# Conv planes kept with rows of 57, so that each tap reads one contiguous run

## The diff under test

The planes XN and HL get rows of 57 elements: 56 pixels and one zero, which is the right border of one row and the left border of the next. X1, the products, the weights and the hidden tiles get the same rows, so a block is 456 elements (WIDE) and not 448. Each tap of each block is then one contiguous run of 456, at an offset; the convolution is not clipped at edges, its taps go in plain order, and the middle tap's product on DVE is one operation over both halves and not two. The residual is written packed, in rows of 56, over X1 for the store, and POOL waits for one more store. W2D moves to spare space of X1. The core of the diff (other sizes of 448 become 456 likewise):

```diff
+WP = W + 1
+WIDE = ROWS * WP
+FLAT = HP * WP + 4
...
-        X1 = sb("X1", [P, 2, KT, PIX])
-        XN = sb("XN", [P, KT, HP, HP])
-        HL = sb("HL", [P, 2, HP, KT, HP], F16)
-        PROD = sb("PROD", [P, RING, KT, BLK])
-        T = sb("T", [P, 2, BLK], F16)
-        WH = sb("WH", [TPT * WROWS, 2, BLK], F16)
-        WZ = sb("WZ", [TPT * WROWS, 2, WT, BLK], F16)
+        X1 = sb("X1", [P, 2, KT, NB * WIDE])
+        XN = sb("XN", [P, KT, FLAT])
+        HL = sb("HL", [P, 2, KT, FLAT], F16)
+        PROD = sb("PROD", [P, RING, KT, WIDE])
+        T = sb("T", [P, 2, WIDE], F16)
+        WH = sb("WH", [TPT * WROWS, 2, WIDE], F16)
+        WZ = sb("WZ", [TPT * WROWS, 2, WT, WIDE], F16)
         CW = sb("CW", [P, 2, KT, TAPS, KT * P], F16)
-        XS = sb("XS", [P, 2, KT, BLK], F16)
+        XS = sb("XS", [P, 2, KT, WIDE], F16)
...
-        def rows_of(j):
-            return slice(1 + ROWS * j, 1 + ROWS * (j + 1))
+            return PS[:, SCR:SCR + KT, 0:WIDE] if g < NB else PS[:, CONV:CONV + KT, 0:WIDE]
 
         def cols_of(j):
             return slice(BLK * j, BLK * (j + 1))
 
-        def grid(ap):
-            return ap.rearrange("p (r c) -> p r c", c=W)
+        def wide_of(j):
+            return slice(WIDE * j, WIDE * (j + 1))
+
+        def inner(j):
+
+            return slice(WP * (1 + ROWS * j) + 1, WP * (1 + ROWS * (j + 1)) + 1)
+
+        def tap_of(j, k):
+            di, dj = divmod(k, 3)
+            start = WP * (ROWS * j + di) + dj
+            return slice(start, start + WIDE)
+
+        def pixels(ap):
+
+            return ap.rearrange("p t (r c) -> p t r c", c=WP)[:, :, :, 0:W]
+
+        def pixels_of_one(ap):
+            return ap.rearrange("p (r c) -> p r c", c=WP)[:, :, 0:W]
+
+        def rows4(ap):
+            return ap.rearrange("p t (r c) -> p t r c", c=W)
 
...
-            eng.tensor_tensor(XS[:, 1, :, :].rearrange("p t (r c) -> p t r c", c=W), XN[:, :, rows_of(b), 1:1 + W],
-                              XS[:, 0, :, :].rearrange("p t (r c) -> p t r c", c=W), ALU.subtract).then_inc(xl_ready, 1)
+            eng.tensor_tensor(XS[:, 1, :, :], XN[:, :, inner(b)], XS[:, 0, :, :], ALU.subtract).then_inc(xl_ready, 1)
 
...
+                        pool.wait_ge(stored[min(j + 1, NB - 1)], (n - 1) * 16)
...
-                di, dj = divmod(k, 3)
-                shifted = XN[:, :, ROWS * j + di:ROWS * j + di + ROWS, dj:dj + W]
-                weights = grid(PS[:, BCAST + (parity + j + k) % 2, 0:BLK])
+                shifted = XN[:, :, tap_of(j, k)]
+                weights = PS[:, BCAST + (parity + j + k) % 2, 0:WIDE]
+                both = weights.rearrange("p (t s) -> p t s", t=1).to_broadcast([P, KT, WIDE])
                 if k == TAPS - 1 and early(g):
                     dst = LAST
                 elif k == TAPS - 1:
-                    dst = PS[:, SCR:SCR + KT, 0:BLK]
+                    dst = PS[:, SCR:SCR + KT, 0:WIDE]
                 else:
                     dst = PROD[:, k % RING, :, :]
-                dst = dst.rearrange("p t (r c) -> p t r c", c=W)
                 if k == TAPS // 2:
 
-                    for t in range(KT):
-                        ins = dve.scalar_tensor_tensor(out=dst[:, t], in0=weights, scalar=BACK[:, parity, 0:1],
-                                                       in1=shifted[:, t], op0=ALU.add, op1=ALU.mult)
+                    ins = dve.scalar_tensor_tensor(out=dst, in0=both, scalar=BACK[:, parity, 0:1], in1=shifted,
+                                                   op0=ALU.add, op1=ALU.mult)
                 else:
-                    both = weights.rearrange("p (t r) c -> p t r c", t=1).to_broadcast([P, KT, ROWS, W])
                     ins = dve.tensor_tensor(dst, both, shifted, ALU.mult)
...
                 for t in range(KT):
-                    ins = dve.scalar_tensor_tensor(out=HL[:, 1, rows_of(b), t, 1:1 + W], in0=HL[:, 0, rows_of(b), t, 1:1 + W],
-                                                   scalar=-LOSCALE, in1=grid(PS[:, SCR + t, 0:BLK]), op0=ALU.mult, op1=ALU.add)
+                    ins = dve.scalar_tensor_tensor(out=pixels_of_one(HL[:, 1, t, inner(b)]),
+                                                   in0=pixels_of_one(HL[:, 0, t, inner(b)]), scalar=-LOSCALE,
+                                                   in1=pixels_of_one(PS[:, SCR + t, 0:WIDE]), op0=ALU.mult, op1=ALU.add)
                 ins.then_inc(low_ready, 1)
 
             def residual(n, parity, b, t):
 
                 dve.wait_ge(conv_done, (n * NB + b) * KT + t + 1)
-                o = X1[:, parity, t, cols_of(b)]
-                dve.scalar_tensor_tensor(out=o, in0=PS[:, CONV + t, 0:BLK], scalar=CSC[:, t:t + 1], in1=o,
-                                         op0=ALU.mult, op1=ALU.add).then_inc(final_done, 1)
+                packed = X1[:, parity, t, cols_of(b)].rearrange("p (r c) -> p r c", c=W)
+                dve.scalar_tensor_tensor(out=packed, in0=pixels_of_one(PS[:, CONV + t, 0:WIDE]), scalar=CSC[:, t:t + 1],
+                                         in1=pixels_of_one(X1[:, parity, t, wide_of(b)]), op0=ALU.mult, op1=ALU.add
+                                         ).then_inc(final_done, 1)
 
...
-            MIDDLE = TAPS // 2
-            tile_order = [(t, k, h) for t in range(KT) for k in range(TAPS) if k != MIDDLE for h in range(2)]
-            tile_order = [(0, MIDDLE, 0), (0, MIDDLE, 1)] + tile_order + [(KT - 1, MIDDLE, 0), (KT - 1, MIDDLE, 1)]
+            tile_order = [(t, k, h) for t in range(KT) for k in range(TAPS) for h in range(2)]
             conv_order = [(o, t, k, h) for o in range(KT) for t, k, h in tile_order]
...
-                    di, dj = divmod(k, 3)
-                    r0 = 1 if b == 0 and di == 0 else 0
-                    r1 = ROWS - 1 if b == NB - 1 and di == 2 else ROWS
-                    c0, c1 = (1 if dj == 0 else 0), (W - 1 if dj == 2 else W)
-                    ins = pe.matmul(grid(PS[:, CONV + o, 0:BLK])[:, r0:r1, c0:c1], CW[:, h, t, k, P * o:P * (o + 1)],
-                                    HL[:, h, ROWS * b + di + r0:ROWS * b + di + r1, t, dj + c0:dj + c1],
+                    ins = pe.matmul(PS[:, CONV + o, 0:WIDE], CW[:, h, t, k, P * o:P * (o + 1)], HL[:, h, t, tap_of(b, k)],
                                     start=first, stop=last)
```

More of the change, by code:

```diff
@@ L101, in program @@
         X = sb("X", [P, 2, KT, PIX])
-        X1 = sb("X1", [P, 2, KT, PIX])
-        XN = sb("XN", [P, KT, HP, HP])
-        HL = sb("HL", [P, 2, HP, KT, HP], F16)
-        PROD = sb("PROD", [P, RING, KT, BLK])
-        T = sb("T", [P, 2, BLK], F16)
-        WH = sb("WH", [TPT * WROWS, 2, BLK], F16)
-        WZ = sb("WZ", [TPT * WROWS, 2, WT, BLK], F16)
+        X1 = sb("X1", [P, 2, KT, NB * WIDE])
[5 more added lines that the diff above has]
+        WZ = sb("WZ", [TPT * WROWS, 2, WT, WIDE], F16)
         CW = sb("CW", [P, 2, KT, TAPS, KT * P], F16)
-        XS = sb("XS", [P, 2, KT, BLK], F16)
+        XS = sb("XS", [P, 2, KT, WIDE], F16)
         W1 = sb("W1", [P, 2, KT, 2 * MID], F16)
         W2F = sb("W2F", [P, TAPS * WROWS])
-        W2D = sb("W2D", [P, TAPS * WROWS])
         W2 = sb("W2", [P, 2, TAPS * WROWS], F16)
@@ L141, in program @@
         HID, WTILE, BCAST, SCR, CONV = 0, 1, 2, 4, 6
-        STAT = slice(BLK, BLK + 2)
+        STAT = slice(WIDE, WIDE + 2)
         x_loaded = [sem(f"x_loaded{t}") for t in range(KT)]
@@ L192, in program @@
         IDENT = spare[:, KT * TAPS * KT * P:KT * TAPS * KT * P + P]
-        LAST = spare[:, KT * TAPS * KT * P + P:KT * TAPS * KT * P + P + KT * BLK].rearrange("p (t s) -> p t s", t=KT)
-        W1F = spare[:, KT * TAPS * KT * P + P + KT * BLK:][:, 0:KT * 2 * MID].rearrange("p (t m) -> p t m", t=KT)
+        LAST = spare[:, KT * TAPS * KT * P + P:KT * TAPS * KT * P + P + KT * WIDE].rearrange("p (t s) -> p t s", t=KT)
+        W1F = spare[:, KT * TAPS * KT * P + P + KT * WIDE:][:, 0:KT * 2 * MID].rearrange("p (t m) -> p t m", t=KT)
+        W2D = spare[:, KT * TAPS * KT * P + P + KT * WIDE + KT * 2 * MID:][:, 0:TAPS * WROWS]
         TENSOR_TAPS = (0, 2, 4, 6)
@@ L209, in sum_banks @@
         def sum_banks(g):
-            return PS[:, SCR:SCR + KT, 0:BLK] if g < NB else PS[:, CONV:CONV + KT, 0:BLK]
-        def rows_of(j):
-            return slice(1 + ROWS * j, 1 + ROWS * (j + 1))
+            return PS[:, SCR:SCR + KT, 0:WIDE] if g < NB else PS[:, CONV:CONV + KT, 0:WIDE]
         def cols_of(j):
             return slice(BLK * j, BLK * (j + 1))
-        def grid(ap):
-            return ap.rearrange("p (r c) -> p r c", c=W)
+        def wide_of(j):
[12 more added lines that the diff above has]
+            return ap.rearrange("p t (r c) -> p t r c", c=W)
         def conv_block(im, j):
@@ L295, in _ @@
         def _(pool):
-            pool.memset(XN[:, :, :, :], 0.0).then_inc(border_ready, 1)
-            pool.memset(HL[:, :, :, :, :].rearrange("p h r t c -> p (h r t c)").bitcast(F32), 0.0).then_inc(border_ready, 1)
```

(48 more changed lines are left out.)

## The computation

```python
x = gn(x0)                                            # groups of 8 channels
t = relu(bn(einsum('bchw,oc->bohw', x, w1)))          # 256 -> 64 channels
weight = einsum('bchw,oc->bohw', t, w2) + b2          # 64 -> 16 groups * 9 taps
patches = stack([pad(x)[:, :, i:i+H, j:j+W] for i in range(3) for j in range(3)])
x1 = x0 + (weight * patches).sum(taps)                # weight shared by 16 channels
bin_w = mean(abs(w), axis=(1, 2, 3)) * sign(w)        # 256 x 256 x 3 x 3
out = x1 + conv3x3(gn(x1), bin_w, padding=1)
```

## Where the time went without the edit

| | before |
|---|---|
| time, median of 3 | 2303.44 us (2303.26 to 2304.51) |
| profiled execution, its span | 2304.5 us |
| PE busy, matmuls | 2143.9 us (93%), 10628 |
| DVE busy | 2059.5 us (89%) |
| POOL busy | 1677.8 us (73%) |
| ACT busy | 1309.0 us (57%) |
| chain of waits, by engine | PE 68%, DVE 18%, issue 7%, POOL 5% |
| PE's longest wait | L779 on DVE's WZ (L621), 120.9 us in 62 times |
| granted TensorE clock, mean | 0.975 of full speed |

### One profiled run, no edit

One profiled execution on the slowest core, in us unless ns is written; L12 is line 12 of the kernel. 1 busy time (PEld: TensorE's weight loads), 2 busy tenths in 40 slices (PEclk: granted clock), 3 DMA queues, 4 the chain that ended last, 5 costly groups with the idle time before them and its releaser, 6 DMA issues.

```text
span 2304.5 us, 34291 instructions
## 1 busy us (share of the span) xinstructions
PE 2143.9 (93%) x10628; PEld 1065.6 (46%) x10628; DVE 2059.5 (89%) x2684; ACT 1309.0 (57%) x2005; POOL 1677.8 (73%) x779
## 2 busy tenths in 40 slices
PE   5679999999999999999999999999999999999999
PEld 2334444444544444454444544444454444445554
DVE  7999999999999999999999999999999999999721
ACT  6766575655747566574656657465574756545320
POOL 5777777777877787787877878777787777778700
PEclk9899999999999999999999999999999999999999
DMA  4100202011020100202020020201102020000001
GB/s 161 56 1 17 80 25 80 25 38 69 25 81 25 73 27 25 81 30 76 25 80 25 25 82 25 80 25 57 50 25 81 25 81 25 17 24 33 25 36 37
DMA packets 36920, 108.19 MB, mean 47 GB/s; under 512 B 2944, under 2 KB 32224, under 8 KB 32736
## 3 DMA queue, kind: packets, MB, share of 16 engines
q1 hardware_dynamic: 36704, 105.62, 12.0%
HBM read 54.23 MB, written 51.38 MB: 46 GB/s over the span
## 4 chain that ended last, share of the span: by engine, by line
PE 68%; DVE 18%; issue 7%; POOL 5%; DVEq 0%; DMA 0%; ACT 0%; SPq 0%; POOLq 0%; ACTq 0%
PE PS L815 53%; PE PS L790 6%; DVE PROD L602 5%; PE PS L779 5%; POOL X L350 4%; PE PS L768 3%; DVE WZ L621 2%; DVE TMP L553 2%; DVE XS L248 2%; DVE PS L602 2%; DVE MSQ L542 2%; POOL X L305 1%; DVE HL L628 0%; DVE X L602 0%; DVE X L636 0%
## 5 line engine op out<-in xcount | busy, mean ns | idle before, releaser
L815 PE MATMUL PS<-HL,CW 128*128 128x440 f16 (+2 forms) x8064 | 1752.1, 361 | 2.9 <-DVE X L608 2.9
L350 POOL TENSOR_TENSOR X<-X,PROD 128x896 f32<-128x896 f32 x618 | 1344.6, 2176 | 276.5 <-DVE PROD L608 185.2
L815 PEld LDWEIGHTS PS<-HL,CW 128*128 128x128 f16 x8064 | 789.2, 98 | 807.6 <-issue 46.7
L602 DVE TENSOR_TENSOR PROD<-PS,XN 128x896 f32<-128x896 f32 x784 | 848.8, 1084 | 94.9 <-PE PS L790 77.5
L427 ACT ACTIVATE WH<-PS,B,MASK 96x448 f16<-96x448 f32 x336 | 241.6, 719 | 599.8 <-PE PS L779 599.6
L363 ACT ACTIVATE JUNK_X<-X 128x784 f16<-128x784 f32 (+1 forms) x464 | 411.0, 889 | 10.7 <-POOL X L350 10.7
L790 PE MATMUL PS<-WZ,SEL 96*128 96x448 f16 x1008 | 364.1, 361 | 8.7 <-DVE PROD L602 4.0
L350 POOL TENSOR_TENSOR X<-PROD 128x896 f32<-128x896 f32 x103 | 220.1, 2137 | 162.7 <-DVE PROD L602 162.7
L779 PE MATMUL PS<-T,W 128*96 128x448 f16 x672 | 188.1, 362 | 123.3 <-DVE WZ L621 120.9
L636 DVE SCALAR_TENSOR_TENSOR X<-PS,CSC,X 128x448 f32<-128x448 f32 x224 | 150.8, 673 | 96.3 <-PE PS L815 96.3
L621 DVE SCALAR_TENSOR_TENSOR WZ<-PS,B,WH 96x448 f16<-96x448 f32 x336 | 225.8, 672 | 6.1 <-ACT WH L427 6.1
(11 more groups left out here) (70 smaller groups left out, 1000.7 us busy)
## 6 DMA issues: line engine op xcount, KB each, us to landing
out_dram<-X SPq DMA_DIRECT2D x112, 448.0 KB, 2.9
X<-x_dram SPq DMA_DIRECT2D x30, 1568.0 KB, 9.9
X<-x_dram SPq DMA_DIRECT2D x4, 784.0 KB, 6.4
X<-conv_w_dram SPq DMA_DIRECT2D x1, 2304.0 KB, 12.7
W2F<-w2t_dram SPq DMA_DIRECT2D x1, 144.0 KB, 7.3
X<-w1t_dram SPq DMA_DIRECT2D x1, 128.0 KB, 7.8
SEL<-sel_dram SPq DMA_DIRECT2D x1, 72.0 KB, 6.7
GAVG<-group_avg_dram SPq DMA_DIRECT2D x1, 64.0 KB, 8.1
```

Source lines behind the costliest of these rows:

```text
L350: pool.tensor_tensor(acc, PROD[:, 0, :, :] if k == 1 else acc, PROD[:, k % RING, :, :], ALU.add).then_inc(added, 2 if k == 1 else 1)
L602: ins = dve.tensor_tensor(dst, both, shifted, ALU.mult)
L815: ins = pe.matmul(grid(PS[:, CONV + o, 0:BLK])[:, r0:r1, c0:c1], CW[:, h, t, k, P * o:P * (o + 1)], HL[:, h, ROWS * b + di + r0:ROWS * b + ...
```

## Timing with the edit

The kernel now needs 0.63% more time.

The changed kernel took 2316.93 us (2308.84 to 2322.28, five runs) against 2303.26 us before (2299.18 to 2304.51, five runs): ratio 1.0063, 95% interval 1.0045 to 1.0082, so 13.7 us slower. The profiled execution took 2322.28 us; its span is 2320.4 us, at a granted TensorE clock of 0.977 (0.975 before), so the clock has not taken the time. Among the five runs after, the fastest had the highest clock (2308.84 us at 0.982) and the slowest the lowest (2322.28 us at 0.977): their spread goes with the clock.

The account below looks back on a forecast made before the run. PE (busy 93%, 68% of the chain of waits) was taken to set the pace in most blocks, DVE (89%, 18%) in the rest; 0.68 x 17 + 0.18 x 8, about 13 us, gave 2316 us, range 2288 to 2345.

Parts of the forecast that it names:

- PE gets 17 us longer by added columns: PE matmuls over 112 blocks: 72 conv matmuls a block gain 1 ns each, the other 21 gain 3.4 ns; about 17 us.
- the other 21 matmuls of a block: PE matmuls of a block besides its 72 conv matmuls: predicted to gain 3.4 ns each, 0.07 us a block.
- the saved row breaks and the added columns nearly cancel: PE's conv matmuls: contiguous reading saves a per-row cost, 456 columns add time; net 1 ns each, 0.08 us a block.
- DVE's operations grow by 8 us net: DVE per block: products grow some 19 ns each, middle tap's two operations become one; net about 0.07 us, 8 us in all.
- POOL's longer additions and its new wait: GpSimd (POOL): adds grow by 2% but have slack; the new wait is for a store long finished.
- its 13 us: Predicted total slowdown by the chain's shares: 0.68 x 17 for PE plus 0.18 x 8 for DVE, about 13 us.

## Afterwards

### Why the time was near and its reason wrong

**The main cause.** The change made the kernel slower by 13.7 us because it moved DVE's loop to another place in DVE's program. With one operation fewer in each of the 14 blocks ahead of the loop, the loop's first two instructions came to stand, by the theory, at the end of a piece of code. After each of the five jumps back, DVE stops for 2.9 to 3.5 us (3.1 to 3.7 us before) and then, two instructions later, for another 2.2 to 2.5 us: 24.0 us of DVE's idle time in five waits put down to "issue" (4.8 us each, counted over both stops together), and 123 packets of instructions and not 118. Three idle instructions ahead of the changed kernel's loop bring it from 2316.93 to 2307.62 us with the packets back at 118; the kernel before, with 14 instructions fewer ahead of its loop and its loop untouched, goes from 2303.24 to 2321.05 us. That the second stop is a wait for the next piece of code is a reading of these runs: it comes and goes with one packet of instructions per jump (8.2 KB each), and one idle instruction ahead of the loop brings it one instruction nearer to the loop's head. Which packet ends the stop, and how large a piece is, no run shows.

**Why 2.4 us five times costs that much.** A stop of DVE at the head of an image is passed on to PE, which waits for its WZ there: over the run these waits grew from 120.9 to 132.6 us, and 9.3 us of the growth lie in the first block of an image (6.2 us before, 15.5 us after).

```profile
PE PS L797 <- DVE WZ L637: 132.6, 63, 6.9
```

From the first broadcast of image 6 to that of image 7 it is 135.4 us before (818.52 to 953.92), 139.4 us after (821.01 to 960.42) and 135.6 us with three idle instructions ahead of the changed kernel's loop. Over the whole loop, from image 2 to image 14, the changed kernel took 1654.7 us and the kernel before 1638.8: 15.9 us for five second stops of 12.0 us in all. Why each costs 0.8 us more than it lasts is not shown.

**PE gets 17 us longer by added columns: wrong.** The prediction scaled the 192 ns of a contiguous 448-column matmul by the columns to 195 ns at 456, and so made conv 1 ns dearer and the other 21 matmuls of a block 3.4 ns. Measured, a contiguous 456-column conv matmul takes 193 ns (6.95 us for 36), 1 ns less than the 194 ns mean of the clipped ones, and the hidden layer's six matmuls took 1.15 us before and after. Inner blocks got 0.17 us shorter (18.15 to 17.98), the block over the image's edge 0.27 us longer (17.71 to 17.98); with five inner blocks in seven, and both edge blocks taken alike, that is 0.04 us a block less, or 5 us over 112 blocks where 17 us more were forecast. The term was wrong in size and in sign. That the saved row breaks and the added columns nearly cancel was right.

**DVE's operations grow by 8 us net: right in kind, small in effect.** A product went from 1084 to 1101 ns (19 ns were expected), the middle tap from two operations of 676 ns to one of 1162 (1170 expected), and DVE's busy time rose by 3.2 us, in part because the subtraction that fills XS became shorter (103 of them took 173.7 us, and 181.4 before). In the loop none of it shows: with three idle instructions ahead of it, and so without the second stop, images 2 to 13 take 1638.1 us against 1638.8 us.

**POOL's longer additions and its new wait cost nothing: borne out in the loop.** An addition (L350 before, L370 after) went from 2176 to 2214 ns, and none of POOL's idle time is put down to a DMA. Both are part of the changed kernel with three idle instructions ahead of its loop, whose images 2 to 13 are as long as before.

**What the sum left out.** A change of an operation count ahead of a loop was counted as DVE time saved. That it moves the loop in the program was no term of the sum, and it is about 9 to 12 us of the 13.7: with three idle instructions ahead of the loop the changed kernel took 2307.62 us, against 2316.93 us with none and 2319.15 us with one. The forecast of 2316 us met the time by luck: 11.6 us of its 13 us came from PE work that did not grow, and stood in for a stop that no term had.

**What stays open.** With three idle instructions ahead of its loop the changed kernel is still some 4 us above the kernel before (2307.62 against 2303.24 us). The two profiled executions do not hold that difference, as their spans are 2305.0 and 2304.5 us, so it is not shown where it lies. Nor is it shown why the place of the loop made more in the old layout by the measured times (18 us) than in the new one (9 to 12 us). The profiled executions have nearly the same cost in the loop in both: 16.7 us in the old layout, and 16.6 us in the new one between the change and the kernel with three idle instructions. The old layout with its loop moved ran at a granted clock of 0.971 to 0.973, the kernel before at 0.974 to 0.978, and the kernels of the new layout at 0.977 to 0.982 with either place; whether that is the reason was not tried.

### What to carry to other kernels

When a change alters how many instructions an engine has ahead of a hardware loop, look at the jump back in the trace first: the distance between the branch and the loop's next few sequencer instructions, idle time put down to "issue", and the count of instruction packets. Where a second stop shows just behind the head, a few idle instructions ahead of the loop can take it away (here three did and one did not), and only then is the change itself measured. A change of a few tenths of a per cent in a looped kernel should be judged with that place held fixed.

### What had not been expected of the hardware

- From the branch to the loop's third instruction DVE took 3.4 to 3.9 us in the kernel before, and 5.4 to 6.3 us where the second stop came two instructions behind the head (the changed kernel, and the kernel before with its loop moved). The stop could be moved: with one idle instruction more ahead of the loop, it lay between the loop's first and second instruction, 2.4 to 2.6 us long.
- Of the time of a clipped conv matmul, 3 ns could be saved in inner blocks by reading one run and not eight rows (196 to 193 ns), although the run has 8 to 16 columns more; the order of the taps changed with it.
- A second stop of 2.2 to 2.5 us at each of five jumps made the loop longer by more than it lasted: by 3.2 us a jump in the changed kernel, and by 3.3 us in the kernel before with its loop moved.
